# Deformable 3x3 sampling of layer 2: convolution in the middle of a chunk, placings as column tiles, far hats one chunk ahead

## The chip, the cores and the metric

The kernel runs on one core of one Trainium2 chip. The metric is the device time of one execution in microseconds (us); three runs of the kernel before took 1367.30, 1369.71 and 1369.76.

## What is computed

Four residual layers on x of shape (4, 64, 48, 48), each on a group-normalised x. Only the second matters here. It holds two deformable 3x3 convolutions (v = 0, 1), whose outputs are mixed by a gate:

```
off = conv3x3(x, off_w, off_b)          # 9 taps x (dy, dx) for each pixel
py, px = base_y + tap_y + dy, base_x + tap_x + dx
sampled = bilinear_gather(x, py, px)    # (B, C, 9, H, W)
s_v = einsum('bckhw,ock->bohw', sampled, w) + b
fused = wts[:, 0:1] * s0 + wts[:, 1:2] * s1
```

`bilinear_gather` takes four corners with weights (1 - wy)(1 - wx) and so on, and zero outside the image.

## The kernel before

The gather is done as matmuls, in `windows1`. The image is cut into 24 chunks of 8 rows by 48 columns (`CH` = 384 pixels, `NQ` = 24). A chunk is cut into 2 bands of 4 rows and 8 tiles of 6 columns. The pixels that a tile of 4 x 6 can reach lie in a window of 10 x 12 = 120 pixels (`KW`), held on 120 partitions. A matmul of that window (120 x 64 channels) with a matrix of bilinear weights (120 x 9 taps of 24 pixels) gives the samples of a tile. The weights are a product of a y hat and an x hat for each window pixel.

The stages for one chunk, with their helpers (the same names on several engines, since every engine has its own queue, written out by hand):

- **Placing** (`place`, L1587): a matmul of a selection matrix (109 x 128, bf16) with the offsets `o3` (109 x 384) brings the offsets of one slot q onto partitions, into one of the two PSUM banks `pq` (banks 6 and 7). Three slots hold near hats, a fourth (`SLOTS`) the far ones. ScalarE empties it as a magnitude (`magnitude`, L1664 and L1670). GpSimd clips it and splits it into two float16 parts, the hats (L1760 to L1772).
- **Far hats**: after GpSimd's clip SP writes them to DRAM (`far_away`, L1552) and reads them back, broadcast, in three blocks of three planes (`far_back`, L1562).
- **Spreading** (`spread`, L1604): for each of nine planes t six matmuls (two parts of a y pair and an x row) spread the hats over the window. Two PSUM buffers alternate, so plane t + 2 waits for the weights of plane t. ScalarE copies the x part (`keep_x`, L1677), VectorE makes two products (`weight`, L1737 and L1739), which are the bilinear weights `bmat`.
- **Sampling** (`sample`, L1623): eight per chunk, index i; 0 to 3 make the upper band, 4 to 7 the lower. Each is four matmuls (each two instructions in float32) into a `pq` bank, in pairs of column tiles: v = 0 to output partitions 0 to 63, v = 1 to 64 to 127. ScalarE copies it into `smp` (`keep`, L1685).
- **Convolution** (`conv`, L1635): 36 matmuls of 64 x 64, in four tiles at once (v by half h of the chunk), into `pc`, which lies in the same banks 6 and 7. ScalarE and VectorE add the bias (`biased`, L1693 and L1745), ScalarE for v = 0 and VectorE for v = 1.

All users of the two `pq` banks take turns: `turn_of` numbers placings and samplings, turn u uses bank u % 2, and `empty(u)` waits until turn u - 2 is emptied (semaphore `emptied`).

The loop runs n from -1 to 23 and in it i over 5 groups. It spreads the planes of chunk n + 1, samples chunk n and places chunk n + 2. Before, the groups hold planes (0,1), (2,3), (4,5), (6,7), (8); samplings (0,1), (2,3), (4,5), (6,7), none; a placing behind the samplings of groups 0 to 2 (`tail`) and ahead of those of group 3 (`head`). The convolution stands at the end of a chunk and waits for all eight samplings; sampling 0 of the next chunk waits for `sc0` and `sc1`, the two biasings. At the very end GpSimd normalises x for what follows (L1778), once the last weights are made; all engines meet at a barrier behind it.

Of the kernel before, what the change touches and what calls it, by code (L numbers as in the profile page):

```python
# [1470 lines left out]
def windows1(nc, k, o3, bmat, win, sc, smp, temp, xs, xd):  # L1471
# [25 lines left out]
    S4 = smp.rearrange("p (s y x) -> p s y x", s=TAPS, y=ROWS)  # L1497
    size = SLOTS * CH // 2
# [6 lines left out]
    def steps_of(i):  # L1505

        return range(2 * i, min(2 * i + 2, STEPS))

    def tail(n, i):

        return n + 2 < NQ and i < SLOTS

    def head(n, i):

        return n + 2 < NQ and i == SLOTS

    ORDER = (SLOTS,) + tuple(range(SLOTS))
    turn_of = {("place", 0, q): at for at, q in enumerate(ORDER)}
    for n in range(-1, NQ):
        for i in range(GROUPS):  # L1520
            if head(n, i):
                turn_of["place", n + 2, ORDER[i]] = len(turn_of)
            if n >= 0 and 2 * i < PAIRS:
                turn_of["sample", n, 2 * i] = len(turn_of)
                turn_of["sample", n, 2 * i + 1] = len(turn_of)
            if tail(n, i):
                turn_of["place", n + 2, ORDER[i]] = len(turn_of)

    with nc.Block() as block:
        @block.sync  # L1530
        def _(sp):
# [45 lines left out]

        @block.tensor
        def _(pe):
            def empty(u):  # L1580
                if u >= 2:
                    pe.wait_ge(S["emptied"], u - 1)

            def place(m, q):
                u = turn_of["place", m, q]
                empty(u)
                pe.matmul(pq[u % 2][:, 0:CH], k["selp"][:, q, :], o3[:, CH * m:CH * m + CH], start=True, stop=True)\  # L1587
                    .then_inc(S["filled"], 1)
# [50 lines left out]
            for q in ORDER:  # L1639
                place(0, q)  # L1640
            for n in range(-1, NQ):
                for i in range(GROUPS):
                    if n + 1 < NQ:
                        for t in steps_of(i):
                            spread(n + 1, t)
                    if head(n, i):
                        place(n + 2, ORDER[i])
# [1165 lines left out]
```

## Time and profile before

| what | value |
|---|---|
| median of three runs | 1369.71 us |
| profiled execution | 1369.67 us (span 1367.9 us) |
| PE busy | 1123.3 us (82%) |
| PE weight loads | 607.0 us (44%) |
| VectorE busy | 889.0 us (65%) |
| ScalarE busy | 641.7 us (47%) |
| GpSimd busy | 663.8 us (49%) |
| the stage of `windows1` | about 383 to 769 us of the span |
| sampling matmuls (L1623) | 1536, 166.3 us busy, 355 ns each |
| convolution matmuls (L1635) | 1728, 75.7 us busy, 325 ns each |
| spreading matmuls (L1604) | 1296, 100.6 us busy, 348 ns each |

Busy shares are averages over stages with different limits. A float32 matmul is two instructions, so a burst shows twice as many. Matmuls are pipelined, and a matmul's length is not the distance to the next; what a burst costs is read from the start of one burst to the start of the next. In brackets behind a row of the timeline stand the idle time ahead of it and what released it. PEclk is the granted clock of TensorE: 1.00 is 2.4 GHz, 0.50 is 1.2 GHz.

### The profile page before, as it was taken

The page shows a single profiled execution, that of the slowest core. Times are in us where ns is not written, and L with a number is a line of the kernel's source. Part 1 is how long each engine was busy: PE and PEld are TensorE (multiplying, and loading weights), DVE is VectorE, ACT ScalarE, POOL GpSimd, SP SyncE. Part 2 cuts the span into 40 slices and gives each one's busy share as a digit, 9 for nine tenths or more (in the row PEclk, how much of TensorE's full clock was granted, in tenths as well). Part 3 has the DMA queues.
Part 4 walks back from the last instruction along what each step waited for, and adds up shares of the span by engine and source line. Part 5 has one row for each costly group of instructions (what it writes and reads, how often), then busy time and mean ns, then how long its engine had stood idle before and what let it go on. Part 6 is the DMA issues. An engine that isn't in the chain of part 4 may idle for free. (4 is left out here: it accounts for less than half of the span.)

```text
span 1367.9 us, 31420 instructions
## 1 busy us (share of the span) xinstructions
PE 1123.3 (82%) x13256; PEld 607.0 (44%) x13256; DVE 889.0 (65%) x1220; ACT 641.7 (47%) x1096; POOL 663.8 (49%) x503
## 2 busy tenths in 40 slices
PE   3970189878749999999999487799999999998658
PEld 2440077753316666666666343233333333334323
DVE  3788945566956666666666368646666676666623
ACT  1646025353636666666666443144444444445310
POOL 2000011103336676677665430188888888888500
PEclk9985599988859999999999787699999999999769
DMA  4100000001244555555544005000000000001002
GB/s 86 23 1 0 0 3 3 2 18 36 53 129 144 145 162 163 151 148 161 163 148 133 2 1 139 1 1 2 1 2 1 2 1 2 2 10 71 1 18 71
DMA packets 41840, 75.13 MB, mean 55 GB/s; under 512 B 20876, under 2 KB 26093, under 8 KB 40925
## 3 DMA queue, kind: packets, MB, share of 16 engines
q1 hardware_dynamic: 41533, 72.77, 19.0%
q8 instruction: 106, 1.74, 0.6%
q14 instruction: 41, 0.34, 0.1%
q10 hardware_dynamic: 160, 0.30, 0.1%
HBM read 60.73 MB, written 9.33 MB: 51 GB/s over the span
## 5 line engine op out<-in xcount | busy, mean ns | idle before, releaser
L2246 POOL TENSOR_TENSOR arena_sb<-arena_sb 128x768 f32<-128x768 f32 x168 | 323.4, 1925 | 120.5 <-ACT arena_sb L2207 99.8
L2207 ACT ACTIVATE arena_sb<-ps 128x768 f32<-128x768 f32 x216 | 174.8, 810 | 243.4 <-PE ps L2136 241.3
L2261 DVE TENSOR_REDUCE arena_sb<-ps 128x4 f32<-128x1536 f32 x108 | 188.9, 1758 | 127.7 <-PE ps L2103 126.2
L2136 PE MATMUL ps<-arena_sb 33*64 33x384 f32 x1728 | 187.4, 502 | 11.5 <-ACT arena_sb L2207 5.5
L1623 PE MATMUL ps<-arena_sb 120*64 120x216 f32 x1536 | 166.3, 355 | 9.7 <-DVE arena_sb L1745 9.7
L2148 PE MATMUL ps<-arena_sb 64*64 64x384 f32 x1728 | 168.1, 488 | 3.4 <-ACT arena_sb L2214 3.4
L1623 PEld LDWEIGHTS ps<-arena_sb 120*64 120x64 f32 x1536 | 104.2, 136 | 61.2 <-issue 21.9
L1685 ACT ACTIVATE xp_sb<-ps 128x432 f32<-128x432 f32 x192 | 101.9, 531 | 51.2 <-PE ps L1623 47.9
L2103 PE MATMUL ps<-arena_sb 32*128 32x384 f32 x864 | 113.4, 600 | 12.6 <-DVE arena_sb L2261 6.6
L1767 POOL TENSOR_SCALAR xp_sb<-xp_sb 128x384 f32<-128x384 f32 x69 | 102.9, 1492 | 39.7 <-PE ps L1604 28.5
L1739 DVE TENSOR_TENSOR arena_sb<-ps,arena_sb 120x384 f32<-120x384 f32 x216 | 119.5, 553 | 1.1
L1604 PE MATMUL ps<-xn_sb,arena_sb 32*120 32x384 f16 x1296 | 100.6, 348 | 11.8 <-DVE arena_sb L1739 7.9
L1737 DVE TENSOR_TENSOR arena_sb<-ps,xn_sb 120x384 f32<-120x384 f32 x144 | 79.6, 553 | 42.1 <-PE ps L1604 32.2
L2136 PEld LDWEIGHTS ps<-arena_sb 33*64 33x64 f32 x1728 | 58.0, 134 | 110.0 <-ACT arena_sb L2207 86.1
L1677 ACT ACTIVATE arena_sb<-ps 120x384 f32<-120x384 f32 x216 | 96.6, 498 | 15.2 <-PE ps L1604 14.3
L2148 PEld LDWEIGHTS ps<-arena_sb 64*64 64x64 f32 x1728 | 67.7, 135 | 78.7 <-issue 72.1
L1635 PE MATMUL ps<-xp_sb,arena_sb 64*64 64x192 f32 x1728 | 75.7, 325 | 4.4 <-ACT xp_sb L1685 4.4
L2103 PEld LDWEIGHTS ps<-arena_sb 32*128 32x128 f32 x864 | 38.1, 205 | 86.6 <-issue 44.4
L1760 POOL TENSOR_SCALAR xp_sb<-xp_sb 108x384 f32<-108x384 f32 x23 | 34.3, 1492 | 75.9 <-ACT xp_sb L1664 75.9
L184 PE MATMUL ps<-x_sb,pairm_sb 128*128 128x256 f32 x56 | 21.3, 554 | 60.6 <-DVE arena_sb L573 60.6
L1635 PEld LDWEIGHTS ps<-xp_sb,arena_sb 64*64 64x64 f32 x1728 | 63.8, 133 | 16.4 <-ACT xp_sb L1685 12.8
L1604 PEld LDWEIGHTS ps<-xn_sb,arena_sb 32*120 32x120 f16 x1296 | 50.4, 131 | 46.4 <-issue 19.8
(249 smaller groups left out, 1655.8 us busy)
## 6 DMA issues: line engine op xcount, KB each, us to landing
xn_sb<-far_hats SPq DMA_DIRECT2D x96, 270.0 KB
arena_sb<-far_hats SPq DMA_DIRECT2D x48, 270.0 KB
arena_sb<-pixel_major SPq DMA_DIRECT2D x96, 120.0 KB, 4.4
far_hats<-xp_sb SPq DMA_DIRECT2D x24, 162.0 KB
pixel_major<-arena_sb SPq DMA_DIRECT2D x24, 108.0 KB
x_sb<-in_x SPq DMA_DIRECT2D x4, 576.0 KB, 8.4
arena_sb<-arena_sb SPq DMA_DIRECT2D x8, 288.0 KB, 5.6
xn_sb<-in_W SPq DMA_DIRECT2D x1, 2304.0 KB, 8.9
```

Of the source, the lines that this page charges most:

```text
L1604: mm = pe.matmul(out, k["spr"][own, q, :], hat[m % 2][part][own, slot, :], start=(part == 0), stop=(part == 1))
L1623: mm = pe.matmul(out[64 * v:64 * v + 64, :, :, IW * t:IW * t + IW], win[n % 2][0:KW, band, tile, :], weights[:, TAPS * v:TAPS * v + TAPS, ...
L1635: mm = pe.matmul(pc[v][64 * h:64 * h + 64, :], k["dws"][own, t, :], smp[own, at:at + CH // 2], start=(t == 0), stop=(t == TAPS - 1), skip_ ...
L1685: act.activation(S4[:, :, IH * band:IH * band + IH, 2 * IW * pair:2 * IW * pair + 2 * IW], pq[u % 2][:, 0:TAPS * IH * 2 * IW].rearrange("p ...
L1739: v_.tensor_tensor(own[:, 0:CH], p_y[g % 2][:, 0, :], xs[g % XS], ALU.mult).then_inc(S["weights"], 1)
L1767: pool.tensor_scalar(temp[:, q, :], temp[:, q, :], UNIT, UNIT, ALU.min, ALU.subtract)\
L2103: mm = pe.matmul(p_m(m)[:, u, :], q4[own, CH * ib + PT * a:CH * ib + PT * a + PT], k4[own, CH * jc:CH * jc + CH], start=True, stop=True)
L2136: mm = pe.matmul(p_scores(g)[64 * i:64 * i + 64, h, :], kp[own, key:key + 64], qp[own, PIX * b2 + CH * ib:PIX * b2 + CH * ib + CH], start= ...
L2148: mm = pe.matmul(p_o[64 * h:64 * h + 64, i, :], at[64 * i:64 * i + 64, b2 * TPI + j, 64 * h:64 * h + 64], pt[g % SLOTS][64 * i:64 * i + 64 ...
L2207: act.activation(pt[g % SLOTS].rearrange("p (h n) -> p h n", h=2), p_scores(g), ACT.Exp)\
L2246: pool.tensor_tensor(acc, first, pt[g % SLOTS], ALU.add).then_inc(S["pool_added"], 1)
L2261: v.tensor_reduce(part.rearrange("p (a u j) -> p a u j", a=3, u=NB)[:, a, :, jc], p_m(m), AX.X, ALU.max)\
```

## The change

1. The groups get other planes and samplings: planes (0,1), (2,3), (4,5), (6), (7,8), samplings (0,1), (2,3), none, (4,5), (6,7). The convolution stands in the middle group. It takes the upper half of chunk n, whose samplings 0 to 3 are done, and the lower half of chunk n - 1. So there are 25 convolutions: the first has an upper half only, and one more at the end a lower half only. ScalarE biases the upper halves, VectorE the lower ones of the chunk before, and each bank has its own count (`sc0`, `sc1`).
2. A placing becomes two matmuls of 64 output columns (`own = 64 h`), side by side as column tiles. It stands between the planes and the samplings of its group. ScalarE empties it between the copies of the two planes.
3. The far hats are placed, clipped and written one chunk earlier (n + 3 in the last group, after the near hats of n + 2). SP reads back those of n + 2 before it writes those of n + 3. In the opening the write and the broadcasts of chunk 0 stand ahead of the windows of chunks 0 and 1, and the placings of chunk 1 stand right behind the first two planes.

```diff
+    SPREADS = ((0, 1), (2, 3), (4, 5), (6,), (7, 8))
+    SAMPLES = ((0, 1), (2, 3), (), (4, 5), (6, 7))
+    MIDDLE = 2
+    OPENING = [(0, SLOTS)] + [(0, q) for q in range(SLOTS)] + [(1, SLOTS)]
+    def placed(n, i):
+        if n < 0:
+            own = [(1, q) for q in range(SLOTS)] if i == 0 else [(2, SLOTS)] if i == GROUPS - 1 else []
+        else:
+            own = {0: [(n + 2, 0)], 1: [(n + 2, 1)], 3: [(n + 2, 2)], 4: [(n + 3, SLOTS)]}.get(i, [])
+        return [(m, q) for m, q in own if m < NQ]
...
@@ sync
-            window(0)
-            window(1)
             far_away(0)
             for blk in range(3):
                 far_back(0, blk)
+            window(0)
+            window(1)
+            far_away(1)
             for n in range(-1, NQ):
                 if n >= 1 and n + 1 < NQ:
                     window(n + 1)
                 if n + 2 < NQ:
-                    far_away(n + 2)
                     for blk in range(3):
                         far_back(n + 2, blk)
+                if n + 3 < NQ:
+                    far_away(n + 3)
@@ tensor
             def empty(u):
                 if u >= 2:
                     pe.wait_ge(S["emptied"], u - 1)
+                if u in after_conv:
+                    pe.wait_ge(S[f"sc{u % 2}"], 2 * after_conv[u] - 1)
...
-                pe.matmul(pq[u % 2][:, 0:CH], k["selp"][:, q, :], o3[:, CH * m:CH * m + CH], start=True, stop=True)\
-                    .then_inc(S["filled"], 1)
+                for h in range(2):
+                    own = slice(64 * h, 64 * h + 64)
+                    mm = pe.matmul(pq[u % 2][own, 0:CH], k["selp"][:, q, own], o3[:, CH * m:CH * m + CH],
+                                   start=True, stop=True, skip_group_check=True)
+                mm.then_inc(S["filled"], 1)
...
-                    if n:
-                        pe.wait_ge(S["sc0"], n)
-                        pe.wait_ge(S["sc1"], n)
...
-                pe.wait_ge(S["emptied"], turn_of["sample", n, PAIRS - 1] + 1)
+                last = ("sample", n, 3) if n < NQ else ("sample", n - 1, PAIRS - 1)
+                pe.wait_ge(S["emptied"], turn_of[last] + 1)
...
-                        for h in range(2):
+                        for h in halves(n):
...
+                    if i == MIDDLE:
+                        if n >= 0:
+                            conv(n)
+                        continue
+                    for m, q in placed(n, i):
+                        place(m, q)
                     if n >= 0:
+                        for j in SAMPLES[i]:
+                            sample(n, j)
+            conv(NQ)
@@ scalar
-                        for t in steps_of(i):
+                        keep_x(n + 1, SPREADS[i][0])
+                    for m, q in placed(n, i):
+                        magnitude(m, q)
+                    if n + 1 < NQ:
+                        for t in SPREADS[i][1:]:
                             keep_x(n + 1, t)
@@ vector
+                for i in range(GROUPS):
+                    if n + 1 < NQ:
+                        for t in SPREADS[i]:
+                            weight(n + 1, t)
+                    if i == MIDDLE and n >= 1:
+                        biased(n)
+            biased(NQ)
```

TensorE's queue around the end of a chunk before (L1604 spreading, L1587 placing, L1623 sampling, L1635 convolution), from the last two groups of a chunk into the first group of the next:

```order
L1604 MATMUL ps<-xn_sb,arena_sb 120x384 x12
L1587 MATMUL ps<-arena_sb 128x384
L1623 MATMUL ps<-arena_sb 64x36x6 x8
L1604 MATMUL ps<-xn_sb,arena_sb 120x384 x6
L1635 MATMUL ps<-xp_sb,arena_sb 64x192 x36
L1604 MATMUL ps<-xn_sb,arena_sb 120x384 x12
L1623 MATMUL ps<-arena_sb 64x36x6 x8
L1587 MATMUL ps<-arena_sb 128x384
```

And with the change, around the middle group (L1617 spreading, L1599 placing, L1633 sampling, L1646 convolution):

```order
L1617 MATMUL ps<-xn_sb,arena_sb 120x384 x12
L1599 MATMUL ps<-arena_sb 64x384 x2
L1633 MATMUL ps<-arena_sb 64x36x6 x8
L1617 MATMUL ps<-xn_sb,arena_sb 120x384 x12
L1646 MATMUL ps<-xp_sb,arena_sb 64x192 x36
L1617 MATMUL ps<-xn_sb,arena_sb 120x384 x6
L1599 MATMUL ps<-arena_sb 64x384 x2
L1633 MATMUL ps<-arena_sb 64x36x6 x8
```

The convolution moved from behind one plane to behind two, and has one plane instead of two behind it; every placing moved to between planes and samplings.

ScalarE's queue in a group with a placing, before (L1677 the copies of the x planes, L1685 those of the samplings, L1670 the emptying of a placing), into the biasing L1693:

```order
L1677 ACTIVATE arena_sb<-ps 120x384 x2
L1670 ACTIVATE xp_sb<-ps 128x384
L1685 ACTIVATE xp_sb<-ps 128x9x4x12 x2
L1677 ACTIVATE arena_sb<-ps 120x384
L1693 ACTIVATE arena_sb<-ps,dbs_sb 64x192 x2
```

And with the change (L1689, L1699, L1682 and L1706 in their places):

```order
L1689 ACTIVATE arena_sb<-ps 120x384
L1682 ACTIVATE xp_sb<-ps 128x384
L1689 ACTIVATE arena_sb<-ps 120x384
L1699 ACTIVATE xp_sb<-ps 128x9x4x12 x2
L1689 ACTIVATE arena_sb<-ps 120x384 x2
L1706 ACTIVATE arena_sb<-ps,dbs_sb 64x192 x2
L1689 ACTIVATE arena_sb<-ps 120x384
```

The emptying of a placing moved from behind both copies of planes to between them.

SP's queue in the opening, before (L1541 windows, L1552 the far hats' write, L1562 their broadcast):

```order
L1541 DMA arena_sb<-pixel_major 60x512 x8
L1552 DMA far_hats<-xp_sb 108x384
L1562 DMA xn_sb<-far_hats 60x1x1152 x4
L1562 DMA arena_sb<-far_hats 60x1x1152 x2
L1552 DMA far_hats<-xp_sb 108x384
```

And with the change (L1547, L1558, L1568):

```order
L1558 DMA far_hats<-xp_sb 108x384
L1568 DMA xn_sb<-far_hats 60x1x1152 x4
L1568 DMA arena_sb<-far_hats 60x1x1152 x2
L1547 DMA arena_sb<-pixel_major 60x512 x8
L1558 DMA far_hats<-xp_sb 108x384
```

The first write and its broadcasts moved ahead of the windows, and the windows stand ahead of the second write.

## Rows read from the trace of the kernel before

**Rows 1.** Busy time by stretch of the whole program (from:to, its length, busy us and counts, PEclk, DMA share, GB/s).

```profile
400.00:420.00 20.00, 18.22 (x148) 8.98 (x148) 13.13 (x27) 12.03 (x26) 14.52 (x14) 0.69 0.41 124
...
500.00:600.00 100.00, 96.32 (x1262) 62.12 (x1260) 67.40 (x136) 69.06 (x157) 66.22 (x66) 1.00 0.53 152
```

**Rows 2.** Timeline of one chunk in the steady state (start us, length us, engine, line, xcount, [idle before <- releaser]).

```profile
500.46 1.68 PE L1623 MATMUL ps<-arena_sb 120*64 120x216 f32 x16 [0.39 <-DVE arena_sb L1745]
...
502.34 0.86 PE L1604 MATMUL ps<-xn_sb,arena_sb 32*120 32x384 f16 x12
...
503.13 1.68 PE L1623 MATMUL ps<-arena_sb 120*64 120x216 f32 x16
...
504.75 0.34 PE L1587 MATMUL ps<-arena_sb 109*128 109x384 bf16 x1
...
505.01 0.86 PE L1604 MATMUL ps<-xn_sb,arena_sb 32*120 32x384 f16 x12
505.29 0.48 ACT L1670 ACTIVATE xp_sb<-ps 128x384 f32<-128x384 f32 x1
...
508.75 1.85 PE L1623 MATMUL ps<-arena_sb 120*64 120x216 f32 x16
...
509.64 0.56 PEld L1623 LDWEIGHTS ps<-arena_sb 120*64 120x64 f32 x8 [0.34 <-ACT xp_sb L1670]
...
510.53 0.54 PE L1604 MATMUL ps<-xn_sb,arena_sb 32*120 32x384 f16 x6
...
511.23 3.16 PE L1635 MATMUL ps<-xp_sb,arena_sb 64*64 64x192 f32 x72 [0.16 <-ACT xp_sb L1685]
...
514.31 0.86 PE L1604 MATMUL ps<-xn_sb,arena_sb 32*120 32x384 f16 x12
...
514.45 0.85 DVE L1745 TENSOR_SCALAR arena_sb<-ps,dbs_sb 64x192 f32<-64x192 f32 x2 [2.26 <-PE ps L1635]
...
515.56 1.68 PE L1623 MATMUL ps<-arena_sb 120*64 120x216 f32 x16 [0.39 <-DVE arena_sb L1745]
```

**Rows 3.** Durations (ns min/median/max) of the weight loads of placing (L1587) and sampling (L1623).

```profile
L1587 PEld LDWEIGHTS ps<-arena_sb x96: 95/96/114, 383.2 to 735.0; 109*128 109x128 bf16 x96
...
L1623 PEld LDWEIGHTS ps<-arena_sb x1536: 132/136/231, 407.6 to 761.8; 120*64 120x64 f32 x192
```

**Rows 4.** Timeline of the stage's opening, chunks 0 and 1.

```profile
383.46 3.49 SPq L1541 DMA_DIRECT2D arena_sb<-pixel_major  x8
...
387.00 0.37 SPq L1552 DMA_DIRECT2D far_hats<-xp_sb  x1
...
390.42 3.28 SPq L1562 DMA_DIRECT2D xn_sb<-far_hats  x4
...
395.31 0.49 SPq L1552 DMA_DIRECT2D far_hats<-xp_sb  x1
395.96 0.56 DVE L1737 TENSOR_TENSOR arena_sb<-ps,xn_sb 120x384 f32<-120x384 f32 x1 [7.47 <-DMA xn_sb<-far_hats]
...
401.63 3.11 SPq L1562 DMA_DIRECT2D xn_sb<-far_hats  x4
...
407.21 0.56 DVE L1737 TENSOR_TENSOR arena_sb<-ps,xn_sb 120x384 f32<-120x384 f32 x1 [1.70 <-DMA xn_sb<-far_hats]
...
407.62 3.15 PE L1623 MATMUL ps<-arena_sb 120*64 120x216 f32 x16
...
411.14 1.47 PE L1604 MATMUL ps<-xn_sb,arena_sb 32*120 32x384 f16 x12
```

**Rows 5.** Timeline of the stage's last two chunks.

```profile
750.88 0.54 PE L1604 MATMUL ps<-xn_sb,arena_sb 32*120 32x384 f16 x6
...
751.99 0.56 DVE L1739 TENSOR_TENSOR arena_sb<-ps,arena_sb 120x384 f32<-120x384 f32 x1
752.73 16.26 POOL L1778 TENSOR_SCALAR xn_sb<-x_sb,stats_sb 128x2304 f32<-128x2304 f32 x2 [10.95 <-DVE arena_sb L1739]
...
766.18 0.85 DVE L1745 TENSOR_SCALAR arena_sb<-ps,dbs_sb 64x192 f32<-64x192 f32 x2 [10.53 <-PE ps L1635]
```

More of the change, by code:

```diff
@@ L1503, in windows1, with halves @@
     far_dram = k["far"]
[L1505 to L1518, printed above, removed]
+    def halves(n):
+        return range(0 if n < NQ else 1, 2 if n else 1)
+    SPREADS = ((0, 1), (2, 3), (4, 5), (6,), (7, 8))
[8 more added lines that the diff above has]
+        return [(m, q) for m, q in own if m < NQ]
+    turn_of = {("place", m, q): at for at, (m, q) in enumerate(OPENING)}
+    after_conv = {}
     for n in range(-1, NQ):
         for i in range(GROUPS):
[L1521 to L1527, printed above, removed]
+            if n >= 0 and i == MIDDLE:
+                after_conv[len(turn_of)], after_conv[len(turn_of) + 1] = n + 1, n + 1
+            for m, q in placed(n, i):
+                turn_of["place", m, q] = len(turn_of)
+            if n >= 0:
+                for j in SAMPLES[i]:
+                    turn_of["sample", n, j] = len(turn_of)
     with nc.Block() as block:
@@ L1637, in conv @@
                 mm.then_inc(S["conv"], 1)
-            for q in ORDER:
-                place(0, q)
+            for m, q in OPENING:
+                place(m, q)
             for n in range(-1, NQ):
@@ L1643, in _ @@
                     if n + 1 < NQ:
-                        for t in steps_of(i):
+                        for t in SPREADS[i]:
                             spread(n + 1, t)
-                    if head(n, i):
-                        place(n + 2, ORDER[i])
-                    if n >= 0 and 2 * i < PAIRS:
-                        sample(n, 2 * i)
-                        sample(n, 2 * i + 1)
-                    if tail(n, i):
-                        place(n + 2, ORDER[i])
-                if n >= 0:
-                    conv(n)
+                    if i == MIDDLE:
+                        if n >= 0:
+                            conv(n)
+                        continue
+                    for m, q in placed(n, i):
+                        place(m, q)
+                    if n >= 0:
+                        for j in SAMPLES[i]:
+                            sample(n, j)
+            conv(NQ)
         @block.scalar
@@ L1682, in keep @@
                 act.wait_ge(S["filled"], u + 1)
-                if i == 0 and n:
+                if band and not pair:
+                    act.wait_ge(S["conv"], n + 1)
+                elif n and not pair:
                     act.wait_ge(S["conv"], n)
@@ L1690, in biased @@
                 act.wait_ge(S["conv"], n + 1)
-                for h in range(2):
-                    at = CH * n + CH // 2 * h
-                    last = act.activation(sc.rearrange("p h n -> p (h n)")[0:64, at:at + CH // 2],
-                                          pc[0][64 * h:64 * h + 64, :], ACT.Identity,
-                                          bias=k["dbs"][64 * h:64 * h + 64, 1:2])
-                last.then_inc(S["sc0"], 1)
-            for q in ORDER:
-                magnitude(0, q)
+                for v in range(2):
+                    act.activation(scf[64 * v:64 * v + 64, CH * n:CH * n + CH // 2], pc[v][0:64, :], ACT.Identity,
+                                   bias=k["dbs"][0:64, 1 + v:2 + v]).then_inc(S[f"sc{v}"], 1)
+            for m, q in OPENING:
+                magnitude(m, q)
             for n in range(-1, NQ):
@@ L1742, in biased, with far_clip @@
                 v_.wait_ge(S["conv"], n + 1)
[L1743 to L1754 removed]
+                for v in range(2):
+                    v_.tensor_scalar(scf[64 * v:64 * v + 64, CH * n - CH // 2:CH * n], pc[v][64:128, :],
+                                     k["dbs"][64:128, 1 + v:2 + v], None, ALU.add).then_inc(S[f"sc{v}"], 1)
+            for n in range(-1, NQ):
+                for i in range(GROUPS):
+                    if n + 1 < NQ:
+                        for t in SPREADS[i]:
+                            weight(n + 1, t)
+                    if i == MIDDLE and n >= 1:
+                        biased(n)
+            biased(NQ)
         @block.gpsimd
         def _(pool):
[L1758 removed]
+            def far_clip(m):
                 pool.wait_ge(S["emptied"], turn_of["place", m, SLOTS] + 1)
                 pool.tensor_scalar(far, far, 1.0, 1.0, ALU.min, ALU.subtract).then_inc(S["far"], 1)
+            far_clip(1)
+            for m in range(1, NQ):
                 if m >= 2:
```

32 lines of the change are left out of this document (11 added, 21 removed).

## Prediction

> **What bounds the kernel now.** I read first the busy time by stretch, then the timeline of the sampling stage, then its opening and its end. In the middle of the stage TensorE (PE) is busy 96.32 of 100 us at the full granted clock, while VectorE, ScalarE and GpSimd are busy 66 to 69 [rows 1]. So a chunk is bounded by what stands in TensorE's queue and the short waits in it. A chunk lasts 15.10 us (sampling starts at 500.46 and at 515.56 [rows 2]), and 24 chunks make the stage.
>
> The chunk adds up from row to row [rows 2]; the step from one burst's start to the next includes what the change of burst costs. Two planes: 502.34 to 503.13, 0.79. One plane is 0.32 shorter (a burst of 6 matmuls lasts 0.54, of 12 lasts 0.86): 0.47. Two samplings: 503.13 to 504.75, 1.62. A placing: 504.75 to 505.01, 0.26. The convolution: 511.23 to 514.31, 3.08. A chunk has four double planes, one single plane, four sampling pairs, four placings and one convolution: 3.16 + 0.47 + 6.48 + 1.04 + 3.08 = 14.23. Three waits come on top. (a) Behind the convolution: 514.31 to 515.56 is 1.25 instead of 0.79, 0.46 lost until both engines have emptied its output. (b) Ahead of the convolution: 510.53 to 511.23 is 0.70 instead of 0.47, 0.23 lost until the last sampling is emptied. (c) Behind the placing that stands ahead of a sampling pair: that pair takes 508.75 to 510.53, 1.78, so 0.16 is lost because its second sampling waits for ScalarE to empty the placing (0.34 idle, released by L1670). 14.23 + 0.85 = 15.08, against 15.10.
>
> The end of the stage is not TensorE's: GpSimd's normalisation starts when the last weights are done (751.99 + 0.56) and ends at 752.73 + 16.26 = 768.99, behind VectorE's last biasing at 767.03 [rows 5].
>
> **The change, part by part.** *Convolution mid-chunk.* It follows two planes, which cover the emptying of the fourth sampling (0.79 against 0.23 + 0.47 needed before), so (b) goes: -0.23. Wait (a) does not go, it moves. The biasing starts 3.22 behind the convolution's first matmul (511.23 to 514.45) and both engines end their second piece at 4.07 (0.85 long) [rows 2]. Only one plane now stands between, so the placing would be ready at 3.08 + 0.47 = 3.55. Its turn is number 15 in the first chunk (5 in the opening, 4 ahead of chunk 0, 6 in it), and each chunk has 12 turns, so it always takes the odd bank and waits for the second pieces. With a release of 0.05 to 0.26 (515.30 to 515.56 was 0.26) it loses 0.57 to 0.78; had it needed the first piece alone, 0.42 earlier, some 0.15. I take 0.6, nearest to the lower release, since fewer waits are strung together than at that sampling. ScalarE and VectorE now wait for the convolution with the single plane's copy and products behind it; the plane that reuses that bank comes a whole sampling pair later, which hides them.
>
> *Placings as column tiles.* Each now stands between planes and samplings, in the same tile shape as a sampling. No row shows this form. Lower bound: its stream alone, 384 columns once, half of a plane's 0.32, so 0.16; upper bound: today's 0.26. I take 0.16, because the pairs of column tiles at L1623 run side by side (16 matmuls of 345 ns or more in 1.68 us) and the start of a burst, which a sampling pair pays in its 1.62, is paid once for both. Four placings: 0.64 instead of 1.04.
>
> The weight load is where a rule speaks against this. It takes 96 ns for 128 columns today, and 136 ns for the 64 columns of a sampling [rows 3]; at the second price, and exposed, each placing is 0.04 longer. The Trainium skill, TensorEngine Tiling, section Restrictions, says that column tiling disables the fast weight load; no run here shows it for this form. By that rule the sum would be 84 placings x 0.04 = 3.4 us worse, an estimate; this lies in the forecast's own range.
>
> *Emptied between two x planes.* ScalarE's copy of the placing now stands ahead of the second plane's copy. Placing 0.34, copy 0.48, and two releases that I estimate at 0.05: 0.92 behind the placing's start. The second sampling would start at 0.16 + half of 1.46 = 0.89, plus the start of the burst. So it is a near draw: bounds 0 and the 0.16 of (c), I take 0.05, four times. The second plane's copy comes later by one copy; its product on VectorE then ends about 2.7 behind the burst's start, and the plane that reuses its bank stands about 2.8 behind it. That is the thinnest cover here; if it is gone, each group grows by what is missing.
>
> New chunk: 3.16 + 0.47 + 6.48 + 3.08 + 0.64 + 0.6 + 0.2 = 14.63, which is 0.47 less than 15.10. 21 chunks: -9.9; chunk 22, without placings, -0.2.
>
> *Far hats a chunk ahead, broadcasts ahead of the windows.* In the steady state SP's queue has slack: a broadcast goes out during the chunk before the one that needs it, and took 5.54 from issue to use (390.42 to 395.96 [rows 4]) against a chunk of 15. I cost it at nothing there; GpSimd, busy 66 of 100, covers the earlier clip. In the opening the first write is no longer behind the eight window issues (3.49): the first product moves from 395.96 to about 392.5, the first sampling from 407.62 to about 404. But the transfers are served in order: the write issued at 395.31 is released only at 401.63. Windows and first write took 383.46 to 390.42, 6.96; broadcasts and second write 390.42 to 401.63, 11.21. (ScalarE now also waits there for the first write, with plane copies behind it, but no product can start before 392.5 anyway.) The same 18.17, started at about 384.7, ends at 402.9, and only then can chunk 1's broadcasts go: 1.2 later than now. Its first product moves from 407.21 to 408.4, and the burst at 411.14, which now waits for that product's bank, to about 409.5: -1.6. TensorE idles some 3 us ahead of it. The clock was at the lower of its two levels, 1.2 GHz, until 412.4 (0.69 over 400 to 420 [rows 1]) and rose 5 us after the first sampling; a pair takes 3.15 at that level instead of 1.68. If it rises 5 us after 409.5, half-speed work costs about 2.6 more. Together +1, bounds -3.5 and +4.
>
> *The end.* Before, the last single plane starts 3.78 ahead of a chunk's end (510.53 to 514.31) and its product is done 1.67 later (750.88 to 752.55). Now the last planes are two, 0.79 + 1.62 = 2.41 ahead of the end, and their products done about 2.6 later. GpSimd starts 2.3 later against the chunk: +2.3. The 25th convolution (two half ones) adds 3.08 on TensorE and (a) twice more, which brings VectorE's last biasing level with GpSimd, hidden just so.
>
> Sum: -9.9 - 0.2 + 1 + 2.3 = -6.8. The profiled execution took 1369.67, 0.04 under the median of the runs, so 1363.
>
> **Rivals.** *The second sampling waits for the emptying in every group*: (c) four times a chunk instead of once, 0.16 instead of 0.05. For it: the draw above, and VectorE's product close behind. Against it: the copy moved up by one place exactly there. 84 x 0.11 = +9.2: 1372. The Trainium skill, TensorEngine Tiling, section PSUM Bottleneck, says that tiling speeds up TensorE and not the emptying of PSUM, which may become the limit; the 0.34 idle at 509.64 is a case of it.
>
> *The two column tiles run one after the other* (the other side): 0.16 more for each placing, 84 times, +13.4: 1376, slower. It decides from 0.11 per placing on. For it: bf16 in this form is in no row. Against it: the sampling pairs.
>
> *The switch does not go*: the array still pays between placing and sampling, 0.26 a placing as now, 84 x 0.1: 1371. The move then only trades one wait for another.
>
> *The opening gains*: the clock rises no later and the windows do not hold the second write; -3.5 instead of +1: 1358.5.
>
> **How the numbers follow.** A measurement of this kernel can tell about 0.2%, 2.7 us, from no change. Forecast 62% (own range 1358 to 1369): 56 faster, 6 same. Emptying 10%: 1 faster, 5 same, 4 slower. Serial tiles 8%: slower. Switch stays 8%: 6 same, 2 slower. Opening gains 12%: faster. Faster 69, same 17, slower 14. The range 1356 to 1373 leaves out the serial tiles and the far ends.
>
> **What would show it.** Sampling bursts 14.6 us apart in the middle; no idle time ahead of the convolution; about 0.6 ahead of the placing behind it; a placing burst 0.16 to 0.2 ahead of its sampling; the first sampling near 404 with a gap of 3 us behind it; GpSimd's normalisation near 746. Wrong if the groups of plane, placing and sampling last over 2.65 us, or if the opening moves chunk 1's end by more than 4 us either way.

## The result and the profile after

The changed kernel takes 1362.09 us (median of 20 runs), beside 1368.57 us for the kernel before (20 runs). The ratio is 0.9959, with a 95% interval of 0.9946 to 0.9972: faster, by about 5.6 us. The forecast was 1363.0. The profiled execution took 1356.44 us (span 1354.7); it is the fastest of the 20, so a difference between two profiles is not yet the difference between two kernels.

The busy time by stretch of the changed kernel answers to [rows 1] (from:to, its length, PE, PEld, DVE, ACT and POOL busy with counts, granted clock, DMA share, GB/s):

```profile
400.00:420.00 20.00, 16.55 (x153) 9.79 (x152) 8.90 (x18) 10.43 (x23) 9.90 (x10) 0.80 0.47 147
500.00:600.00 100.00, 95.64 (x1359) 61.91 (x1356) 67.91 (x136) 70.66 (x157) 68.85 (x68) 1.00 0.51 157
```

In the opening the granted clock is 0.80 where it was 0.69. In the middle TensorE is still the bound: it is busy 95.64 of 100 us and stands idle for some 4. The timeline of a steady chunk shows where; it answers to [rows 2]:

```profile
500.17 3.16 PE L1646 MATMUL ps<-xp_sb,arena_sb 64*64 64x192 f32 x72
503.26 0.54 PE L1617 MATMUL ps<-xn_sb,arena_sb 32*120 32x384 f16 x6
503.39 0.88 DVE L1757 TENSOR_SCALAR arena_sb<-ps,dbs_sb 64x192 f32<-64x192 f32 x2 [1.42 <-PE ps L1646]
504.42 0.35 PE L1599 MATMUL ps<-arena_sb 109*64 109x384 bf16 x2 [0.62 <-DVE arena_sb L1757]
504.58 1.72 PE L1633 MATMUL ps<-arena_sb 120*64 120x216 f32 x16
505.35 0.56 PEld L1633 LDWEIGHTS ps<-arena_sb 120*64 120x64 f32 x8 [0.24 <-ACT xp_sb L1682]
506.23 0.86 PE L1617 MATMUL ps<-xn_sb,arena_sb 32*120 32x384 f16 x12
507.02 0.35 PE L1599 MATMUL ps<-arena_sb 109*64 109x384 bf16 x2
507.21 1.70 PE L1633 MATMUL ps<-arena_sb 120*64 120x216 f32 x16
508.85 0.86 PE L1617 MATMUL ps<-xn_sb,arena_sb 32*120 32x384 f16 x12
...
514.86 1.37 PE L1646 MATMUL ps<-xp_sb,arena_sb 64*64 64x192 f32 x28
```

From convolution to convolution is 514.86 - 500.17 = 14.69 us, where it was 15.10. Read from start to start: two planes 0.79 (506.23 to 507.02), a placing 0.19 (507.02 to 507.21), a sampling pair 1.64 (507.21 to 508.85), the convolution 3.09. No row stands idle ahead of the convolution any more. Behind it, 503.26 to 504.42 is 1.16 where one plane costs 0.47: 0.69 is lost there. Its releaser is VectorE's biasing, whose second piece ends at 504.27 (503.39 + 0.88); the placing follows 0.15 later. In the list of TensorE's waits from 430 to 730 us this is the only one of the matmuls themselves (us in total, times, longest); the others are waits of weight loads:

```profile
PE ps L1599 <- DVE arena_sb L1757: 13.1, 21, 0.6
```

The opening answers to [rows 4] and the end to [rows 5]. The stage starts 1.66 us earlier in this execution (its first matmul, L1384, stands at 379.81 instead of 381.47), so each time is to be compared with 1.66 added.

```profile
383.01 0.35 SPq L1558 DMA_DIRECT2D far_hats<-xp_sb  x1
...
390.62 0.56 DVE L1750 TENSOR_TENSOR arena_sb<-ps,xn_sb 120x384 f32<-120x384 f32 x1 [3.47 <-DMA xn_sb<-far_hats]
...
393.76 0.36 SPq L1558 DMA_DIRECT2D far_hats<-xp_sb  x1
...
399.86 3.15 SPq L1568 DMA_DIRECT2D xn_sb<-far_hats  x4
...
402.59 2.69 PE L1633 MATMUL ps<-arena_sb 120*64 120x216 f32 x16
...
405.45 0.56 DVE L1750 TENSOR_TENSOR arena_sb<-ps,xn_sb 120x384 f32<-120x384 f32 x1 [4.06 <-DMA xn_sb<-far_hats]
...
408.11 3.05 PE L1633 MATMUL ps<-arena_sb 120*64 120x216 f32 x16
...
420.71 0.86 PE L1617 MATMUL ps<-xn_sb,arena_sb 32*120 32x384 f16 x12
```

Chunk 0's first product stands at 390.62 + 1.66 = 392.28 (395.96 before), and the first sampling comes 3.4 us earlier (402.59 + 1.66 against 407.62). But the second write, issued at 393.76, lets its broadcasts go only at 399.86, and VectorE waits 4.06 us for them ahead of chunk 1's first product. The second pair of samplings, at 408.11, then goes at the lower clock (3.05). So chunk 1, which starts with the burst at 420.71 (423.71 before), gains only 1.3 us.

```profile
728.98 0.86 PE L1617 MATMUL ps<-xn_sb,arena_sb 32*120 32x384 f16 x12
...
742.76 16.27 POOL L1796 TENSOR_SCALAR xn_sb<-x_sb,stats_sb 128x2304 f32<-128x2304 f32 x2 [13.96 <-DVE arena_sb L1752]
...
757.39 0.88 DVE L1757 TENSOR_SCALAR arena_sb<-ps,dbs_sb 64x192 f32<-64x192 f32 x2 [6.76 <-PE ps L1646]
```

Chunk 22 starts at 728.98 (740.81 before), and GpSimd's normalisation starts 13.78 behind it, where it was 11.92: 1.9 later. VectorE's last biasing (758.27) stays just inside GpSimd's end (759.03).

From L1384 to GpSimd's end the stage takes 387.52 us before and 379.22 after, 8.3 less: opening -1.3, chunks 1 to 21 -8.8, the end +1.9, rounded. The rest of a profiled span scatters by several us from one execution to another (975.5 to 982.9 over all thirteen profiles), whatever the kernel. So the experiments are read by the stage first, and then by the medians, which agree with it to within 3 us in every run.

### The profile page after: what moved, and what is told of

Read it like the earlier page. It is cut to its first block and busy times, and to the rows that moved or that the text cites. A ratio compares the mean times of both kernels' runs of the same rounds, so it can differ in the third digit from the quotient of the medians.

```text
span 1354.7 us, 31661 instructions
## 1 busy us (share of the span) xinstructions
PE 1107.0 (82%) x13352; PEld 597.7 (44%) x13352; DVE 888.4 (66%) x1220; ACT 647.4 (48%) x1096; POOL 663.5 (49%) x503
## 5 line engine op out<-in xcount | busy, mean ns | idle before, releaser
L1633 PE MATMUL ps<-arena_sb 120*64 120x216 f32 x1536 | 165.8, 355 | 1.0 <-DVE arena_sb L1757 0.8
L2121 PE MATMUL ps<-arena_sb 32*128 32x384 f32 x864 | 103.6, 552 | 20.9 <-DVE arena_sb L2279 14.9
L1633 PEld LDWEIGHTS ps<-arena_sb 120*64 120x64 f32 x1536 | 101.8, 137 | 42.3 <-ACT xp_sb L1682 15.2
L1699 ACT ACTIVATE xp_sb<-ps 128x432 f32<-128x432 f32 x192 | 102.3, 533 | 34.8 <-PE ps L1633 34.8
L1617 PE MATMUL ps<-xn_sb,arena_sb 32*120 32x384 f16 x1296 | 100.8, 347 | 8.2 <-DVE arena_sb L1752 5.4
L1689 ACT ACTIVATE arena_sb<-ps 120x384 f32<-120x384 f32 x216 | 102.7, 489 | 8.6 <-PE ps L1617 7.9
L1646 PE MATMUL ps<-xp_sb,arena_sb 64*64 64x192 f32 x1728 | 78.9, 325 | 1.3 <-ACT xp_sb L1699 1.3
L2121 PEld LDWEIGHTS ps<-arena_sb 32*128 32x128 f32 x864 | 35.1, 188 | 88.1 <-issue 44.4
L1617 PEld LDWEIGHTS ps<-xn_sb,arena_sb 32*120 32x120 f16 x1296 | 49.6, 131 | 54.2 <-issue 37.2
L1646 PEld LDWEIGHTS ps<-xp_sb,arena_sb 64*64 64x64 f32 x1728 | 65.9, 133 | 12.7 <-ACT xp_sb L1699 8.2
L1788 POOL TENSOR_TENSOR xn_sb<-xp_sb,xn_sb 128x384 f16<-128x384 f32 x69 | 63.4, 919 | 5.9
```

Of the source, the lines that this page charges most:

```text
L1617: mm = pe.matmul(out, k["spr"][own, q, :], hat[m % 2][part][own, slot, :], start=(part == 0), stop=(part == 1))
L1633: mm = pe.matmul(out[64 * v:64 * v + 64, :, :, IW * t:IW * t + IW], win[n % 2][0:KW, band, tile, :], weights[:, TAPS * v:TAPS * v + TAPS, ...
L1646: mm = pe.matmul(pc[v][64 * h:64 * h + 64, :], k["dws"][own, t, :], smp[own, at:at + CH // 2], start=(t == 0), stop=(t == TAPS - 1), skip_ ...
L1689: act.activation(xs[g % XS], p_x[g % 2], ACT.Copy).then_inc(S["x0_out"], 1)
L2121: mm = pe.matmul(p_m(m)[:, u, :], q4[own, CH * ib + PT * a:CH * ib + PT * a + PT], k4[own, CH * jc:CH * jc + CH], start=True, stop=True)
```

## The experiments

Each is the changed kernel with one edit, or a combination named as such; nothing is left out of the computation. *Chunk* is the step between convolutions in the steady state, *stage* the time from L1384 to GpSimd's end in one profile. The experiments ran on three chips, each together with the kernel before, and each ratio is to the kernel before on the same chip: median 1367.95 for the one-tile placing, the old ScalarE order, the convolution at the end and the biasing order; 1369.47 for the two planes, the windows first, the early far write and the three together; 1368.94 for the other three.

| kernel | chunk | stage | median us | ratio to before |
|---|---|---|---|---|
| before | 15.10 | 387.5 | 1368.57 | |
| the change | 14.69 | 379.2 | 1362.09 | 0.9959 [0.9946, 0.9972] |
| one-tile placing | 14.92 | 384.5 | 1364.93 | 0.9982 [0.9968, 0.9996] |
| old ScalarE order | 15.17 | 389.5 | 1371.96 | 1.0029 [1.0016, 1.0041] |
| conv. at the end, groups kept | 16.13 | 409.4 | 1388.98 | 1.0155 [1.0130, 1.0180] |
| conv. behind the last plane | 14.64 | 375.8 | 1356.14 | 0.9913 [0.9889, 0.9937] |
| biasing order | 14.49 | 374.9 | 1357.70 | 0.9930 [0.9913, 0.9946] |
| two planes behind conv. | 14.47 | 374.4 | 1355.74 | 0.9900 [0.9874, 0.9926] |
| windows first | 14.69 | 379.2 | 1361.80 | 0.9939 [0.9919, 0.9960] |
| second far write early | 14.69 | 375.5 | 1358.34 | 0.9916 [0.9899, 0.9932] |
| three together | 14.26 | 366.1 | 1348.20 | 0.9845 [0.9822, 0.9868] |
| conv. back, two edits | 14.40 | 368.4 | 1350.67 | 0.9871 [0.9849, 0.9893] |
| conv. back, two planes | 14.27 | 364.8 | 1346.08 | 0.9830 [0.9806, 0.9854] |

### The placing as one matmul again

```diff
-                for h in range(2):
-                    own = slice(64 * h, 64 * h + 64)
-                    mm = pe.matmul(pq[u % 2][own, 0:CH], k["selp"][:, q, own], ...)
-                mm.then_inc(S["filled"], 1)
+                pe.matmul(pq[u % 2][:, 0:CH], k["selp"][:, q, :], ...).then_inc(S["filled"], 1)
```

> Only the placing is undone: one matmul over all 128 columns again, the order of the work as in the changed kernel. Theory (the two column tiles save the change of tile ahead of each sampling): a placing with the change behind it takes about 0.26 us again where it now takes 0.16 to 0.19, four times a chunk; the chunk, 14.69 us in the changed kernel, becomes 14.9 to 15.05, which over 21 chunks is 4 to 8 us, a time of 1366 to 1370. Rival (only the order of placing and emptying counts, the tiles are worth nothing): 14.65 to 14.72 a chunk, 1361 to 1363.

Measured: 14.92 and 1364.93; the chunk lies where the theory had it, the time 1 us under its range. In the timeline the placing costs 508.51 to 508.78 = 0.27 where the tiles cost 0.19:

```profile
508.51 0.34 PE L1597 MATMUL ps<-arena_sb 109*128 109x384 bf16 x1
508.78 1.68 PE L1630 MATMUL ps<-arena_sb 120*64 120x216 f32 x16
510.39 0.86 PE L1614 MATMUL ps<-xn_sb,arena_sb 32*120 32x384 f16 x12
```

The tiles save 0.08 in three groups and 0.10 behind the convolution. The pair in turn lasts 1.61 and not 1.64: with the placing longer, the second sampling no longer waits for its emptying. Net 0.23 a chunk: what the tiles save, 0.34, is real, and a third of it is given back at the next wait.

### ScalarE's old order

```diff
-                        keep_x(n + 1, SPREADS[i][0])
+                        for t in SPREADS[i]:
+                            keep_x(n + 1, t)
                     for m, q in placed(n, i):
                         magnitude(m, q)
-                    if n + 1 < NQ:
-                        for t in SPREADS[i][1:]:
-                            keep_x(n + 1, t)
```

> Only ScalarE's order is undone: it empties a placing behind both of the following chunk's plane copies again, not between them. TensorE's order stays as in the changed kernel. Theory (the emptying between the planes is what hides the second sampling's wait): in the three groups with two planes the second sampling waits 0.15 to 0.2 us more, the chunk becomes 15.15 to 15.3 us against 14.69, a time of 1371 to 1375. Rival (TensorE's two samplings are long enough to hide either order): 14.69 and 1362.

Measured: 15.17 and 1371.96, slower than the kernel before (1.0029, interval 1.0016 to 1.0041). The wait of the second sampling's weight load grows from 0.24 to 0.40 in each group with two planes, and the pair from 1.64 to 1.79 (503.20 to 504.99):

```profile
503.20 1.86 PE L1633 MATMUL ps<-arena_sb 120*64 120x216 f32 x16
504.11 0.56 PEld L1633 LDWEIGHTS ps<-arena_sb 120*64 120x64 f32 x8 [0.40 <-ACT xp_sb L1682]
504.99 0.86 PE L1617 MATMUL ps<-xn_sb,arena_sb 32*120 32x384 f16 x12
```

Three times 0.15 is nearly the whole 0.48. Without the new order on ScalarE the rest of the change loses time: [rows 2] had this wait in one group (0.34), here it is in three.

### The convolution at the end, the groups kept

```diff
     def halves(n):
-        return range(0 if n < NQ else 1, 2 if n else 1)
+        return range(2)
...
-                    if i == MIDDLE:
-                        if n >= 0:
-                            conv(n)
-                        continue
...
+                if n >= 0:
+                    conv(n)
-            conv(NQ)
```

> Only the place of the convolution is undone: it runs at the end of its own chunk over that chunk's two halves (24 times, not 25), with the tiles and the orders of the changed kernel. Theory (in the middle the sampling ahead of it has been emptied by then): the wait ahead of the convolution comes back with 0.2 to 0.7 us, the one behind it (0.69 us in the changed kernel, with one plane as cover) falls to 0.3 to 0.46; the chunk becomes 14.7 to 15.1 us, likeliest 14.95 to 15.05, a time of about 1368. Rival (the wait merely changes sides of the convolution): 14.65 to 14.72 a chunk, and a time of 1359 to 1362, since one convolution of 3.1 us is saved at the end.

Measured: 16.13 and 1388.98, outside both. The edit did more than it should. The middle group still holds two planes and no samplings, so with the convolution gone three planes stand in a row, and the third waits for VectorE to free the bank of the first:

```profile
510.81 0.86 PE L1617 MATMUL ps<-xn_sb,arena_sb 32*120 32x384 f16 x12
512.52 0.54 PE L1617 MATMUL ps<-xn_sb,arena_sb 32*120 32x384 f16 x6 [0.86 <-DVE arena_sb L1745]
```

510.81 to 512.52 is 1.71 instead of 0.79, so three planes in a row cost 0.9 us a chunk. The convolution, too, now stands directly behind a sampling pair and waits 0.63 for its emptying. The run does not answer whether the convolution should stand where it stood before; the next one does.

### The convolution behind the last plane

The same edit, with the groups of the kernel before:

```diff
-    SPREADS = ((0, 1), (2, 3), (4, 5), (6,), (7, 8))
-    SAMPLES = ((0, 1), (2, 3), (), (4, 5), (6, 7))
-    MIDDLE = 2
+    SPREADS = ((0, 1), (2, 3), (4, 5), (6, 7), (8,))
+    SAMPLES = ((0, 1), (2, 3), (4, 5), (6, 7), ())
...
-        own = {0: [(n + 2, 0)], 1: [(n + 2, 1)], 3: [(n + 2, 2)], 4: [(n + 3, SLOTS)]}.get(i, [])
+        own = {0: [(n + 2, 0)], 1: [(n + 2, 1)], 2: [(n + 2, 2)], 3: [(n + 3, SLOTS)]}.get(i, [])
```

> The convolution's place undone without the fault of the run with the convolution at the end: the five groups are reordered too, so that the convolution follows the ninth plane and has the next chunk's two planes behind it, as in the kernel before; tiles, ScalarE's order and far hats as changed. The work without waits is 3.16 + 0.47 + 3.09 + 4 x 1.64 + 3 x 0.19 + 0.16 = 14.0 us a chunk. Theory (the move of the convolution is worth nothing: the wait merely changes sides): 0.2 to 0.3 us of wait ahead of the convolution and 0.25 to 0.4 us behind it, some 0.1 at second samplings, a chunk of 14.55 to 14.75 us against 14.69, and 1.5 to 3 us less at the end (no 25th convolution, the last plane earlier): 1358 to 1362. Rival (as the prediction had it, the move buys the 0.23 us ahead of the convolution and more): 14.85 to 15.0, 1364 to 1367.

Measured: 14.64 and 1356.14. The chunk is the theory's, the time some 2 us under the lower end of its range.

```profile
506.96 0.54 PE L1617 MATMUL ps<-xn_sb,arena_sb 32*120 32x384 f16 x6
507.67 3.16 PE L1646 MATMUL ps<-xp_sb,arena_sb 64*64 64x192 f32 x72 [0.16 <-ACT xp_sb L1694]
510.75 0.86 PE L1617 MATMUL ps<-xn_sb,arena_sb 32*120 32x384 f16 x12
511.92 0.35 PE L1599 MATMUL ps<-arena_sb 109*64 109x384 bf16 x2 [0.31 <-DVE arena_sb L1750]
512.15 1.68 PE L1633 MATMUL ps<-arena_sb 120*64 120x216 f32 x16
```

Ahead of the convolution 0.71 - 0.47 = 0.24 is lost, behind it 1.17 - 0.79 = 0.38 and 0.07 more ahead of the sampling (0.23 instead of 0.16): 0.69, just what the changed kernel loses behind it alone. So, with the other two parts in place, the first part of the change bought nothing in the steady state; it costs 0.05 a chunk, and the stage is 3.4 us longer with it (1.1 in the chunks, the rest in the opening and at the end, where the 25th convolution and the two last planes stand).

### The order of the biasing

```diff
             def biased(n):
-                for v in range(2):
+                for v in (1, 0):
```

(on ScalarE and on VectorE)

> Both engines bias the convolution's second bank first and its first bank second, all else as in the changed kernel. The placing behind the convolution waits for the second bank. Theory (TensorE's 0.69 us of waiting there is the time until VectorE's second biasing piece is done): the second bank is free 0.4 to 0.5 us earlier, and TensorE then waits for the first bank with the next sampling, part of what is won; the chunk becomes 14.4 to 14.6 us against 14.69, a time of 1356 to 1360. Rival (the wait is the way of the semaphores or the emptying of the sampling before, not the order of the pieces): 14.69 and 1362.

Measured: 14.49 and 1357.70.

```profile
502.29 0.54 PE L1617 MATMUL ps<-xn_sb,arena_sb 32*120 32x384 f16 x6
503.00 0.35 PE L1599 MATMUL ps<-arena_sb 109*64 109x384 bf16 x2 [0.17 <-DVE arena_sb L1757]
503.45 1.68 PE L1633 MATMUL ps<-arena_sb 120*64 120x216 f32 x16
```

The placing waits 0.24 (0.71 - 0.47) instead of 0.69, the sampling behind it now 0.29 (0.45 - 0.16) for the other bank. So 0.16 of the wait goes. 0.04 more is won because the pair (503.45 to 505.06, 1.61) no longer waits for the placing's emptying: 0.20 together, for reversing two loops.

### Two planes behind the convolution

```diff
-    SPREADS = ((0, 1), (2, 3), (4, 5), (6,), (7, 8))
+    SPREADS = ((0, 1), (2,), (3, 4), (5, 6), (7, 8))
```

> The spreads of a chunk go in groups of 2, 1, 2, 2, 2 and not 2, 2, 2, 1, 2 planes, so that the convolution has two planes behind it and the group ahead has one. Theory (TensorE's 0.69 us behind the convolution is uncovered time of the biasing): the second plane covers 0.39 us of it, the wait falls to about 0.3 us; the group with one plane then loses 0 to 0.15 us to the emptying; chunk 14.35 to 14.5 us, a time of 1354 to 1358. Rival (the group that loses its plane waits as much as is won): 14.65 to 14.75, 1362.

Measured: 14.47 and 1355.74. The wait behind the convolution is 0.37 (502.33 to 503.49 is 1.16 for two planes, 0.79), and the group with one plane loses 0.09 (placing 0.23, and the pair ends at 512.92 after 1.69):

```profile
502.33 0.86 PE L1617 MATMUL ps<-xn_sb,arena_sb 32*120 32x384 f16 x12
503.49 0.35 PE L1599 MATMUL ps<-arena_sb 109*64 109x384 bf16 x2 [0.30 <-DVE arena_sb L1757]
...
511.00 0.35 PE L1599 MATMUL ps<-arena_sb 109*64 109x384 bf16 x2
511.23 1.76 PE L1633 MATMUL ps<-arena_sb 120*64 120x216 f32 x16
```

### The opening: the windows first, and the second far write early

```diff
+            window(0)
+            window(1)
             far_away(0)
             for blk in range(3):
                 far_back(0, blk)
-            window(0)
-            window(1)
             far_away(1)
```

> Only the order of the opening on SyncE is undone: the two windows ahead of the first far write, the second far write behind it. Theory (the opening gained because chunk 0's broadcasts start earlier): in the profile the first sampling comes 2.5 to 4 us later after the positions' copy than in the changed kernel (22.8 us there), but chunk 1's first product, which ends the opening, shifts by at most 1 us, since its broadcasts are queued behind the same bytes; the time goes up by 0 to 2 us, the chunk stays 14.69. Rival (the opening is worth what its first sampling shows): 3 to 4 us slower, 1365 to 1366.

```diff
             for blk in range(3):
                 far_back(0, blk)
+            far_away(1)
             window(0)
             window(1)
-            far_away(1)
```

> The second far write goes ahead of the two windows on SyncE's queue too, all else as in the changed kernel, where it was held 6 us behind chunk 0's broadcasts. Theory (TensorE's wait of 4.06 us ahead of chunk 1's first product is that write's wait): chunk 1's broadcasts arrive 2 to 4 us earlier, that wait shrinks to 0 to 2 us, and the time falls by 2 to 4 us to 1358 to 1360. Rival (the transfers are bound by their bytes, or the low granted clock of the opening stretches the work into the same time): within 1 us of 1362.

With the windows first (L1384 at 382.85) the first sampling stands 26.1 us behind L1384, as before, and not 22.8. But the second convolution (429.75) stands 46.90 behind it, in the changed kernel (426.72) 46.91. The stage is equal, and the time with it. So the new order of the opening's transfers is worth nothing: what it gains for chunk 0 is lost waiting for chunk 1, whose first product stands 25.97 behind L1384 with the windows first and 25.64 in the changed kernel.

With the second write early (L1384 at 383.14):

```profile
393.40 0.50 SPq L1558 DMA_DIRECT2D far_hats<-xp_sb  x1
...
400.70 3.15 SPq L1568 DMA_DIRECT2D xn_sb<-far_hats  x4
...
405.39 2.99 PE L1633 MATMUL ps<-arena_sb 120*64 120x216 f32 x16
406.64 0.56 DVE L1750 TENSOR_TENSOR arena_sb<-ps,xn_sb 120x384 f32<-120x384 f32 x1 [2.45 <-DMA xn_sb<-far_hats]
408.31 0.87 PE L1617 MATMUL ps<-xn_sb,arena_sb 32*120 32x384 f16 x12
409.30 1.70 PE L1633 MATMUL ps<-arena_sb 120*64 120x216 f32 x16
```

Chunk 1's broadcasts go out 17.6 us behind L1384 and not 20.1, its first product stands 23.5 behind it and not 25.6. The 4.06 us, which the expectation put down to TensorE, are VectorE's. Here they are 2.45, and the pair at 405.39 covers them, so TensorE has no gap behind that pair, and from 408.31 on its work goes at the upper level of the clock (granted 1.00). The write is still held 7.3 us (393.40 to 400.70) by chunk 0's broadcasts in front of it, the last of which lets VectorE go on at 400.26; only the windows no longer stand there. The stage is 3.7 us shorter, and the median 3.5 us under that of the run with the windows first, timed on the same chip.

### Combinations

The biasing order, the early write and the two planes together:

> The biasing order, the early second far write and the two planes behind the convolution together. Theory (the biasing order and the second plane cover the same 0.69 us, so they add up to no more than that): chunk 14.15 to 14.4 us against 14.69, the opening 2 to 4 us shorter; a time of 1350 to 1355, faster than before and than the change. Rival (the release of the other bank, or of the group that has one plane, takes their place): 14.5 to 14.6 and 1358 or more.

Measured: 14.26 and 1348.20, the time 2 us under the theory's range. The gains of the biasing order (0.20 a chunk) and of the second plane (0.22) add up, to 0.43, and the opening's 3.7 comes on top. Then the same kernel with the convolution behind the last plane, first with the biasing order and the early write, then with two planes ahead of it too (`SPREADS` = (0,1), (2,3), (4,5), (6), (7,8)):

> The run with the convolution behind the last plane, with the biasing order reversed and the second far write early. Theory: the wait behind the convolution falls by 0.25 to 0.4 us, since two planes now cover it; a chunk of 14.2 to 14.45 us, the opening 3 to 4 us shorter; a time of 1347 to 1352, level with the three edits together on the convolution mid-chunk (14.26 us a chunk, 1348.2). Rival (the wait ahead of the convolution grows by what is won): 14.5 and more, 1353 or more.

> As the run with the convolution back and two edits, but with two planes ahead of the convolution as well (groups of 2, 2, 2, 1, 2 planes). Theory: the wait ahead of the convolution goes too; the group with one plane loses about 0.1 us to the emptying; a chunk of 14.1 to 14.3 us; a time of 1345 to 1350, if the two last planes don't put off GpSimd's normalisation by more than 2 us. Rival (GpSimd's late start at the end takes it back): 1350 to 1352.

Measured: 14.40 and 1350.67; 14.27 and 1346.08, both as the theories had them, except that the first is not level with the three together: the 0.23 ahead of its convolution is left (502.73 to 503.43 for one plane). The last is the fastest of all: ratio 0.9830, 16 us under the changed kernel in the median and 14.4 in the stage. TensorE's queue there, around the convolution (two planes, from 500.18, stand ahead of it without a wait between):

```profile
500.97 3.16 PE L1646 MATMUL ps<-xp_sb,arena_sb 64*64 64x192 f32 x72
504.06 0.86 PE L1617 MATMUL ps<-xn_sb,arena_sb 32*120 32x384 f16 x12
504.85 0.35 PE L1599 MATMUL ps<-arena_sb 109*64 109x384 bf16 x2
505.22 1.68 PE L1633 MATMUL ps<-arena_sb 120*64 120x216 f32 x16
```

Two planes on both sides cover the emptying ahead and the first biasing behind; 0.21 is left (504.85 to 505.22 is 0.37 for a placing of 0.16). It is the wait for the second biasing, whose last piece ends on VectorE at 505.07 (504.19 + 0.88); the sampling follows 0.15 later, at 505.22. Its chunk equals that of the three edits together, and it is 1.3 us shorter in the stage.

## Why the prediction was right

The time came out within 1 us of the forecast, and its main step within 0.06 us: a chunk of 14.69 where 14.63 was said. That the time came so near is partly luck. In the stage the terms sum to -8.3 where -6.8 was said: the chunks gave 1.1 less than forecast, the opening 2.3 more, and the end was 0.2 better. The medians show less than the stage, which brings the time back to the forecast.

- **Placings as column tiles.** 0.16 was taken; it is 0.16 behind the convolution and 0.19 elsewhere, so the four cost 0.73 a chunk and not 0.64. The switch between placing and sampling is gone, and the two tiles run side by side (the two matmuls start at 504.418 and 504.421 in the trace), so the rivals *the two column tiles run one after the other* and *the switch does not go* fall. The Trainium skill (TensorEngine Tiling, section Restrictions) says that column tiling disables the fast weight load. The trace agrees in direction: the load takes 106 ns for the 64 columns of a tile, and 96 ns for 128 columns in the run with one tile (the 136 ns that the prediction set beside it are those of a float32 load). But the price does not show in the time: the placing with its slower load is 0.08 shorter, not longer.
- **Emptied between two x planes.** 0.05 a group was taken, and 0.02 to 0.04 stands in the pairs (1.63 to 1.65 against 1.61 without the wait). Against the 1.62 of the sum the four pairs are 0.08 longer, where 0.2 was taken. The rival *the second sampling waits for the emptying in every group* is half true: the weight load of that sampling does wait, 0.24, but the pair grows by only 0.03, so most of that wait is covered by the matmuls ahead of it. The run with ScalarE's old order shows what the new order there saves, 0.15 a group. The Trainium skill (TensorEngine Tiling, section PSUM Bottleneck) says that tiling speeds up TensorE but not the emptying of PSUM. The run with one tile agrees: of the 0.34 a chunk that the tiles save, 0.11 comes back as the wait for the emptying.
- **Convolution mid-chunk.** The wait ahead of it went, and the one behind it was put at 0.6, between 0.57 and 0.78; it is 0.69. This is the term of the chunk that was mis-sized where the mechanism was right: the release of the waiting placing took 0.15 behind VectorE's last piece, where the sum stayed near the lower end of 0.05 to 0.26, and the pieces end 4.10 behind the convolution's start, not 4.07. It cost 0.09 a chunk against the forecast. The placings cost 0.09 more as well and the emptying gave 0.12 back, so the chunk is 0.06 longer, and 21 chunks gave 8.8 us and not 9.9. The prediction had waits (a) and (b), 0.69 together, become 0.6; the run with the convolution behind the last plane shows that this part buys nothing at all. What carried the gain of 0.41 is the placings (1.04 to 0.73) and the wait for their emptying (0.16 to 0.08).
- **The opening.** +1 was said and -1.3 came: wrong in sign, inside the bounds. The step that failed is "The same 18.17, started at about 384.7, ends at 402.9". From the first write to chunk 1's broadcasts it took 383.01 to 399.86, 16.85 and not 18.17. So TensorE's gap ahead of chunk 1 was 1.34 and not some 3. The clock did not follow the assumption of a rise 5 us after the first sampling either: it was at 1.2 GHz to 404.7, 2.1 us behind that sampling, at 2.4 GHz to 408.1, and again at 1.2 GHz to 411.5. The rival *the opening gains* had the sign, but the windows do hold the second write, as the run with that write early shows. Nor did the gain come from the order of the transfers: the run with the windows first has the first sampling at 26.1 us, as the kernel before, and gains the 1.3 us behind it. There 1.1 of them lie between the first sampling and the second pair (407.62 to 412.53 before, 4.91, and 408.92 to 412.69, 3.77; in the steady state 2.67 and 2.62), as the lower clock ends 28.9 us behind L1384 there and not 30.9. Why it ends earlier no run shows.
- **Far hats a chunk ahead.** Costed at nothing in the steady state. No PE wait from 430 to 730 us names a DMA. Undoing it by itself was not tried.
- **The end.** +2.3, and -0.2 for chunk 22, were said, and +1.9 came for both, by the mechanism named.

The terms as measured, 8.8 + 1.3 - 1.9 = 8.2, are what the stage shows (8.3). The medians show 5.6 by the ratio and 6.5 by their difference, and the interval reaches to 7.4. The run with the windows first, whose stage is as long as the changed kernel's, came out 8.4 us under the kernel before on its chip. So the 5.6 may be low by chance; no run settles it.

## What to carry to other kernels

Moving a long step in an engine's queue moves its two waits: one ahead of it, until what it reads is ready, and one behind it, until its banks are free again. What counts is the cover, the other work that stands on each side. So count that work on both sides before moving the step, and try the cheap things first: free first the bank that is asked for first, and regroup the work that covers. An edit to one engine's order is worth its gain only with the matching edit on the engine that empties: here the change without ScalarE's new order was slower than the kernel before. And where a transfer waits, look at the bytes queued ahead of it: a write of one small tensor moved ahead of two windows was worth 3.7 us.

## What was not expected of the hardware

The granted clock in the changed kernel's opening rose at 404.7, fell at 408.1 and rose again at 411.5 (the stretches' busy times and, third from last, the granted clock):

```profile
396.00:404.00 8.00, 6.47 (x42) 2.61 (x44) 3.88 (x8) 3.33 (x8) 3.46 (x5) 0.50 0.52 166
404.70:408.10 3.40, 1.76 (x20) 0.71 (x18) 2.65 (x6) 1.15 (x3) 1.70 (x3) 0.99 0.68 214
408.20:411.50 3.30, 3.30 (x24) 1.82 (x23) 1.15 (x3) 1.69 (x4) 2.45 (x3) 0.50 0.44 135
```

TensorE was busy 6.47 of the 8 us from 396 to 404, ahead of the rise; in the stretch that follows the rise it was busy 1.76 of 3.40 and stood 1.34 us ahead of the planes at 406.62. Then the clock fell, and the next pair took 3.05 us instead of 1.70. In the run with the second write early TensorE had no such gap. There the clock rose at the same distance behind L1384 (25 us) and stayed:

```profile
408.20:411.50 3.30, 3.30 (x44) 1.90 (x42) 2.46 (x5) 2.70 (x6) 2.49 (x3) 1.00 0.55 184
```

The 3.7 us that this run gained can be read from start to start. 0.5 lie ahead of the first pair (22.78 and 22.25 behind L1384). 1.6 lie between the first and the second pair, where the gap is (402.59 to 408.11, 5.52, and 405.39 to 409.30, 3.91). 1.55 lie between the second pair and the convolution, where there is no gap, only the lower clock (408.11 to 412.09, 3.98, and 409.30 to 411.73, 2.43). So the lower clock behind the gap cost about as much as the gap itself.
